# Value products of an attention kernel issued in pairs at every eighth step, over twelve exponential buffers

### What is the reference?

```
xn = layernorm(x)
q, k, v = heads(xn @ Wq.T + bq), heads(ctx @ Wk.T + bk), heads(ctx @ Wv.T + bv)
scores = einsum('bhqd,bhkd->bhqk', q, k) / sqrt(8)
attn = softmax(where(mask, scores, -1e9))
x = x + einsum('bhqk,bhkd->bhqd', attn, v) @ Wo.T + bo
x = x + top2_experts(layernorm(x))
```

### What does the change do?

One group of value products at every fourth step becomes two groups, one directly behind the other, at every eighth step (s = 9, 17, 25, and s = 1 of the next batch, which takes the groups 6 and 7). The last batch's groups 6 and 7 follow its last step. The exponentials go through twelve buffers in place of eight, and as 12 doesn't divide 32 the buffer's number is counted over the batches. The masked side of TensorE's code is written out like the other, and no longer a loop.

```diff
-    NST, NS, NPR = 3, 2, 8
+    NST, NS, NPR = 3, 2, 12
...
-                                    probs[(4 * k + j) % NPR][:, :], start=(kc == 0), stop=(kc == KC - 1))
+                                    probs[(CH * n + 4 * k + j) % NPR][:, :], start=(kc == 0), stop=(kc == KC - 1))
...
-                    if s % 4 == 1 and s > 1:
+                    if s % 8 == 1 and s > 1:
+                        values(i, s // 4 - 2, par)
                         values(i, s // 4 - 1, par)
                     if s == 1 and later(i):
+                        values(i - 1, 6, 1 - par)
                         values(i - 1, 7, 1 - par)
...
-                if masked:
-                    rolled(pe, lambda: None, lambda i, par: steps(i, par, True))
-                else:
-                    unrolled(lambda: None, lambda i, par: steps(i, par, False))
+                unrolled(lambda: None, lambda i, par: steps(i, par, masked))
+                values(B - 1, 6, (B - 1) % 2)
                 values(B - 1, 7, (B - 1) % 2)
...
-                k = (CH * n + c - NPR) // 4 if isinstance(n, int) else 8 * n + (c - NPR) // 4
+                k = 8 * n + (c - NPR) // 4
...
-                act.activation(probs[c % NPR][:, :], ps_t[bank_of(c)[0]][:, :], ACT.Exp, scale=SCALE).then_inc(s_exp, 1)
+                act.activation(probs[(CH * n + c) % NPR][:, :], ps_t[bank_of(c)[0]][:, :], ACT.Exp, scale=SCALE).then_inc(s_exp, 1)
```

### Where does the old version spend its time?

How to read it: one execution, slowest core, us unless ns; L and a number is a source line. 1 busy time by engine, 2 the same in 40 slices (tenths; PEclk the granted TensorE clock), 3 DMA queues, 4 the chain that set the end, 5 groups by cost and what they waited for, 6 DMA issues and landing times.

```text
span 402.1 us, 6927 instructions
## 1 busy us (share of the span) xinstructions
PE 337.1 (84%) x1873; PEld 159.3 (40%) x1873; DVE 268.8 (67%) x719; ACT 224.4 (56%) x491; POOL 206.3 (51%) x356
## 2 busy tenths in 40 slices
PE   2248719799999979979997998999975989999994
PEld 1021202233333423332432432333313766667794
DVE  6808707677978948866885887888363756655463
ACT  2117106566787757757676676676863544445331
POOL 6556522271646765675576571260660366545554
PEclk9999957999999989998999999999996999999998
DMA  4975299905434534355164154100221322221163
GB/s 127 241 211 147 84 336 407 354 28 133 133 117 109 145 89 148 71 156 160 37 181 123 45 143 123 39 27 4 70 83 47 82 66 58 72 73 42 39 185 104
DMA packets 40723, 48.67 MB, mean 121 GB/s; under 512 B 4636, under 2 KB 30364, under 8 KB 40684
## 3 DMA queue, kind: packets, MB, share of 16 engines
q1 hardware_dynamic: 34748, 34.59, 31.9%
q10 hardware_dynamic: 3920, 9.44, 6.2%
q0 software_dynamic: 2016, 4.16, 3.1%
HBM read 24.42 MB, written 23.56 MB: 119 GB/s over the span
## 4 chain that ended last, share of the span: by engine, by line
PE 59%; POOL 12%; issue 11%; DVE 7%; DMA 6%; SPq 2%; ACT 1%; DVEq 0%; POOLq 0%
PE ps_s L748 12%; PE ps_pv L783 11%; PE ps_t L763 10%; PE ps_s L979 6%; POOL x_slots L588 4%; DVE nmax L1272 4%; PE ps_pv L1001 3%; PE ps_b L719 2%; DMA qst<-nrow 2%; PE ps_s L1034 1%; PE ps_t L1034 1%; DMA qst<-q_stack 1%; PE ps_a L791 1%; POOL nsp L520 1%; PE ps_b L723 1%
## 5 line engine op out<-in xcount | busy, mean ns | idle before, releaser
L1272 DVE TENSOR_REDUCE nmax<-ps_s 128x1 f32<-128x512 f32 x256 | 168.2, 685 | 71.3 <-PE ps_s L748 68.6
L1117 ACT ACTIVATE probs<-ps_t 128x512 f32<-128x512 f32 x256 | 142.0, 600 | 58.3 <-PE ps_t L763 57.9
L748 PE MATMUL ps_s<-kst,qst 96*128 96x512 bf16 x256 | 104.4, 411 | 8.6 <-DMA qst<-q_stack 5.0
L763 PE MATMUL ps_t<-qst,kst 102*128 102x512 bf16 x256 | 98.5, 392 | 12.3 <-issue 9.3
L783 PE MATMUL ps_pv<-probs,vx 128*32 128x512 f32 x512 | 68.7, 609 | 1.7 <-ACT probs L1117 1.5
L683 POOL DMA_INDIRECT y_pairs<-probs,desty x35 | 33.9, 970 | 42.5 <-DVE probs L1495 41.2
L763 PEld LDWEIGHTS ps_t<-qst,kst 102*128 102x128 bf16 x256 | 25.5, 101 | 75.0 <-ACT probs L1117 47.6
L748 PEld LDWEIGHTS ps_s<-kst,qst 96*128 96x128 bf16 x256 | 25.4, 100 | 57.0 <-DVE nmax L1272 41.9
L588 POOL DMA_INDIRECT x_slots<-pay,posi x28 | 27.8, 994 | 12.4 <-issue 6.4
L1490 DVE SCALAR_TENSOR_TENSOR probs<-probs,xb,ps_s 128x256 f32<-128x256 f32 x35 | 16.8, 480 | 22.2 <-ACT probs L1211 22.2
L520 POOL TENSOR_TENSOR nsp<-nmax,zero 128x16 bf16<-128x16 f32 x16 | 3.4, 213 | 53.5 <-DVE nmax L1272 38.4
(11 more groups left out here) (197 smaller groups left out, 529.8 us busy)
## 6 DMA issues: line engine op xcount, KB each, us to landing
x_slots<-blank ACTq DMA_DIRECT2D x4, 2080.0 KB, 20.0
kst<-k_stack SPq DMA_DIRECT2D x16, 384.0 KB, 4.2
qst<-q_stack SPq DMA_DIRECT2D x16, 384.0 KB, 5.4
k_stack<-ks SPq DMA_DIRECT2D x8, 384.0 KB
xb<-x_slots SPq DMA_DIRECT2D x35, 65.0 KB, 1.8
ctx_sb<-in_ctx_t SPq DMA_DIRECT2D x8, 256.0 KB, 2.9
k_stack<-ks SPq DMA_DIRECT2D x8, 256.0 KB
wst<-in_w SPq DMA_DIRECT2D x8, 256.0 KB, 3.5
```

The lines of the kernel that those rows point to most:

```text
L748: ins = pe.matmul(ps_s[s % NS][:, :], qst[par][0:ROWS, e, p, t * P:(t + 1) * P], kst[par][0:ROWS, p, :], start=True, stop=not masked)
L763: ins = pe.matmul(bank[:, :].rearrange("k (e q) -> k e q", e=2), kst[par][0:KROWS, p, ks_], qst[par][0:KROWS, :, p, :], start=True, stop=n ...
L1117: act.activation(probs[c % NPR][:, :], ps_t[bank_of(c)[0]][:, :], ACT.Exp, scale=SCALE).then_inc(s_exp, 1)
L1272: dve.tensor_reduce(nmax[:, g, 2 * t + e, j:j + 1], ps_s[s % NS][:, :], AX.X, ALU.max, negate=True).then_inc(s_max, 1)
```

### How long did it take before?

| | |
|---|---|
| time, median of 3 runs | 406.45 us (406.4 to 407.13) |
| the profiled execution's own time | 403.89 us |
| its span | 402.1 us |
| TensorE (PE) busy | 337.1 us, 84% |
| VectorE (DVE) busy | 268.8 us, 67% |
| ScalarE (ACT) busy | 224.4 us, 56% |
| GpSimd (POOL) busy | 206.3 us, 51% |
| value products (L783), first and last start | 63.7 us and 299.8 us |
| mean granted clock | 0.962 |

### Faster or slower?

Change in run time: +2.0%.

The changed kernel took 414.81 us (median of 4, 411.04 to 416.29) against 406.42 us for the kernel before (median of 4, 404.21 to 407.13). The ratio is 1.020, with a 95% interval of 1.012 to 1.028: 8.4 us slower. The profiled executions took 411.04 us (span 409.3) and 403.89 us (span 402.1), so the two traces differ by 7.2 us of span.

What follows compares the result with a forecast made beforehand. The prediction took TensorE and VectorE to share the attention part's limit. From 406.45 us, 2.5 saved, 4.5 lost in batches with tiles and 2 in the last gave near 410, lowered to 409 us; range 401.5 to 415 us.

Steps and rivals of the forecast that it cites:

- TensorE and VectorE share the limit in the attention part: Attention part: TensorE sets the pace where projections and transposes stand between groups; elsewhere tiles wait for banks that row maxima free.
- Pairing saves 0.1 to 0.2 us a pair, 2 to 3 us where TensorE sets the pace: Steps into and out of value groups: 32 pairs save 3 to 6 us, about half of the time counting: 2 to 3 gained.
- VectorE idles 1.5 us for each pair against twice 0.64 or 0.69 us: Row maxima around a pair: TensorE is away 1.9 us in place of 1.0, while VectorE has at most two maxima in hand.
- That costs 0.1 to 0.3 us a pair, 3 to 6 us in all: Batches with tiles, about 28 pairs: VectorE's idle time costs this, as TensorE can't run ahead afterwards.
- The last batch loses 2 to 3 us, as ScalarE runs out of chunks: Last batch: ScalarE idles some 0.7 us in each of three pairs and the last group no longer hides: 2 to 3 us.
- VectorE's small work may fall into the longer gap: VectorE's longer idle time at pairs may take in its small work: forecast 409 us in place of near 410.
- The strongest way to the other side, TensorE sets the pace and the saving comes through whole: TensorE paces nearly everywhere, VectorE's idle time swallows normalisations and moments: about 401.5 us; chance of any faster result 0.34.
- ScalarE is what suffers: Rival from the follow-ups: ScalarE starved of chunks or held by its copy; with short maxima pairs stay 5 us or more slower.

### Why was the prediction right in its direction and too small in its size?

The prediction was 409 us, with a range of 401.5 to 415 us; the kernel took 414.8 us against 406.4 us before. The direction and the main mechanism held, the size did not: 2.6 us of loss were forecast and 8.4 us measured.

**The main cause.** The loss is the pairing's: with single groups again, but with the twelve buffers and the written-out masked side kept, the kernel took 405.4 us, ratio 0.9999. Two groups of value products back to back keep TensorE from making scores for 1.86 us at once in place of 1.00 us. VectorE holds at most two tiles of scores in its two banks, so it runs dry, and once the pair is over it can only do the maxima at its own pace. TensorE's wait for row maxima rose from 1.8 to 5.7 us. When each maximum was taken over half of the columns, 422 ns in place of 684, that wait was gone and pairing cost 4.2 us in place of 9.4.

**The second cause, which the prediction didn't have.** Work on the way to the output stands at fixed steps, and some of its links had relied on a value group between them to cover the latency of the link before. The group at s = 5 stood between the transpose of the raw output and the transpose of the normalised result; the group at s = 13 stood ahead of the transpose of the second normalised input. Without them TensorE waits 4.8 us and 1.9 us there, by the waits of the trace, where that view had no wait before. A third link, the DMA that brings a batch's row maxima in for its first chunk, went from 2.7 to 4.4 us. With the row maxima shortened, moving the first two links behind pairs took 5.7 us off the paired kernel (403.04 to 397.36 us), and nothing off the one with single groups (398.85 and, in one execution, 399.03 us). With whole maxima the same move brought nothing: the two waits went, the wait for row maxima rose from 5.7 to 9.1 us, and the time was 415.9 us against 414.8. With both causes taken away, pairing cost nothing (397.4 against 398.85 us). The two causes overlap, and their shares aren't settled: over the whole kernel shortening the maxima takes 5.2 us off the 9.4 us that pairing costs, and moving the links 3.6 us; in the three batches that ran at full clock in all traces it is 1.2 and 1.9 us of 4.4. VectorE's limit is called the main one because the paired kernel gained nothing from the links while it stood.

Point by point:

- *TensorE and VectorE share the limit in the attention part.* Held. Shorter maxima alone took 6.6 us off the kernel with single groups.
- *Pairing saves 0.1 to 0.2 us a pair, 2 to 3 us where TensorE sets the pace.* The saving is 0.24 us a pair, above the bounds, and the value products are busy for 5.7 us less. How much of it reaches the end is not separately shown; in the seventh batch some 1 us of saving stood against 2.6 us of added waits.
- *VectorE idles 1.5 us for each pair against twice 0.64 or 0.69 us.* Held: 1.35 and 1.54 us in the trace.
- *That costs 0.1 to 0.3 us a pair, 3 to 6 us in all.* This is the step that failed. The pairs' gaps were compared with the gaps of before, and nothing was asked about the steps between pairs. Tiles alone were late by 1.0 us more in the seventh batch, 0.25 us a pair, within the bounds; but the two uncovered links added 1.2 us a batch and the DMA ahead of the next batch 0.35 us, which the sum had no term for. All together that is 0.65 us a pair. The product was also cut short: 28 pairs at 0.1 to 0.3 us are 2.8 to 8.4 us, not 3 to 6. Over the six batches in the middle the net loss is 6.0 us as traced, and about 7.6 us at the same clock: the trace before holds one more stretch of 3.4 us at a granted clock of 0.50, which costs 1.6 us (31.64 against 33.27 us for the same batch). The forecast's sum had 4.5 - 2.5 = 2 us net for everything ahead of the last batch.
- *The last batch loses 2 to 3 us, as ScalarE runs out of chunks.* It lost 1.5 us: 23.99 to 25.50 us. The term was over-sized; which wait makes up the 1.5 us wasn't looked into.
- *VectorE's small work may fall into the longer gap.* That was the reason for going down from 410 to 409 us. Normalisation and moments stay between pairs. In the seventh batch the tiles that came late were those behind the moments and behind the routing's small work, between pairs. Nothing in the trace supports the correction.
- *The strongest way to the other side, TensorE sets the pace and the saving comes through whole.* It didn't happen, as VectorE's limit was real. With both obstacles removed the paired kernel came level: 397.4 us against 398.85 us with single groups.

A rival was that ScalarE is what suffers, as its copy of the raw output waits for both groups. That wait did grow, from 7.3 to 23.2 us, but ScalarE's wait for chunks fell from 57.9 to 51.3 us, and TensorE's weight loads waited for exponentials for 7.9 us in place of 47.6. No run moved the copy, but with short maxima and the links moved it still stands behind pairs, and pairing cost nothing there (397.4 against 398.85 us). So that rival isn't what costs the time.

What stays open: the experiment that set the two groups two steps apart (414.3 us) recovered nothing, although single absences were short again. Its trace shows a new wait of VectorE, 0.79 us for the output projection in the batch read, and the old wait at the attention result. How much each contributed wasn't measured. Nor is it settled why moving the links with whole maxima costs 4.6 us with single groups (405.4 to 410.05 us), how much the third link, the DMA with the row maxima, is worth by itself, or how large each cause's share is.

### What carries over to other kernels?

Before work on the fullest engine is bunched to save switches, compare the longest absence that results with what its consumers hold in their buffers. Here 1.86 us stood against two banks of 0.6 to 0.7 us each; the buffers that were enlarged, for the exponentials, weren't those that ran empty. Then go through the fixed-step work one by one and ask which latency the moved block had been covering: a link that showed no wait in the profile may have had none only because of the block that is being moved. And when a wait disappears and the time doesn't, look for the row to which it was handed.

### What did the runs show of the hardware that was not expected?

- Two groups of four float32 products into 32 partitions each, back to back, take 1.86 us to the next chunk, against 2 x 1.00 us singly, and save one entry of 0.10 us besides: 0.24 us for each round trip between the bf16 scores and these groups.
- Maxima over 512 columns stand about 0.60 us apart in a chain, though each lasts 684 ns by the profile; over 256 columns each lasts 422 ns. Half the columns don't halve the time.
- A stretch of 3.4 us at a granted clock of 0.50 made a batch 33.27 us long in place of 31.64 us, with the same instructions. The kernel before and the one with the pairing undone took the same time, but their traces have 6.8 and 10.2 us of such stretches in the same six batches; so lengths are compared only beside their clock.
- The spread of the changed kernel's executions is larger than that of before: 411.0 to 416.3 us against 404.2 to 407.1 us.
